# One batch of the head made ahead of the other: order of loads, transposes, keys and first queries in a fused attention and expert kernel

**Trace summary.** How to read it: one execution, slowest core, us unless ns; L and a number is a source line. 1 busy time by engine, 2 the same in 40 slices (tenths; PEclk the granted TensorE clock), 3 DMA queues, 4 the chain that set the end, 5 groups by cost and what they waited for, 6 DMA issues and landing times.

```text
span 300.8 us, 5302 instructions
## 1 busy us (share of the span) xinstructions
PE 287.7 (96%) x1864; PEld 235.8 (78%) x1864; DVE 227.8 (76%) x414; ACT 152.0 (51%) x305; POOL 67.6 (22%) x48
## 2 busy tenths in 40 slices
PE   7889999999999999999989899999999999999995
PEld 3657677777777776688778788888888888888895
DVE  2677787878787878654578987877877888877876
ACT  1557677777777778884438222333223332333310
POOL 0700000000000000240020344433444334443420
PEclk9699999999999999999999999999999999999998
DMA  7930211212221140031010555444555455544102
GB/s 242 300 99 3 75 55 58 70 60 66 65 63 46 51 163 0 2 105 52 2 52 2 138 160 173 153 135 159 165 157 144 154 159 171 163 137 160 48 1 70
DMA packets 14434, 30.69 MB, mean 102 GB/s; under 512 B 2192, under 2 KB 2960, under 8 KB 14416
## 3 DMA queue, kind: packets, MB, share of 16 engines
q1 hardware_dynamic: 14416, 30.45, 32.9%
HBM read 29.79 MB, written 0.66 MB: 101 GB/s over the span
## 4 chain that ended last, share of the span: by engine, by line
PE 82%; DVE 8%; ACT 4%; DMA 2%; issue 2%; POOL 1%; SPq 1%; DVEq 0%; POOLq 0%
PE twin L1024 29%; PE twin L1075 14%; PE twin L915 9%; PE twin L902 8%; PE twin L887 5%; PE twin L934 4%; PE twin L888 4%; PE twin L857 4%; DMA ctx_sb<-in_ctx 2%; ACT prob L372 2%; DVE nmax L601 2%; PE twin L825 1%; PE twin L808 1%; DVE Q L549 1%; PE twin L841 1%
## 5 line engine op out<-in xcount | busy, mean ns | idle before, releaser
L297 POOL TENSOR_TENSOR ffn_lo<-ffn_raw,ffn_hi 128x768 fp32r<-128x768 f32 x33 | 60.9, 1847 | 183.5 <-ACT ffn_hi L332 183.5
L476 ACT ACTIVATE probT<-twin 128x512 f32<-128x512 f32 x32 | 19.1, 598 | 80.5 <-PE twin L1024 80.5
L1024 PE MATMUL twin<-nT_hi,ffn_hi 128*128 128x512 f32 (+1 forms) x144 | 54.5, 378 | 0.0
L1024 PE MATMUL twin<-nT_hi,ffn_lo 128*128 128x512 f32 (+1 forms) x144 | 54.2, 377 | 0.0
L1024 PE MATMUL twin<-nT_lo,ffn_hi 128*128 128x512 f32 (+1 forms) x144 | 54.2, 376 | 0.0
L1075 PE MATMUL twin<-ffn_hi,Q 128*128 128x256 f32 x264 | 51.7, 280 | 0.8 <-DVE Q L746 0.8
L739 DVE TENSOR_TENSOR prob<-probT 128x512 f32<-128x512 f32 x29 | 45.5, 1569 | 2.2
L601 DVE TENSOR_REDUCE nmax<-twin 128x2 f32<-128x1024 f32 x32 | 39.1, 1221 | 9.4 <-PE twin L888 8.7
L332 ACT ACTIVATE probT<-twin 128x1024 f32<-128x1024 f32 x32 | 33.0, 1031 | 26.0 <-PE twin L902 25.8
L372 ACT ACTIVATE prob<-twin,nmax 128x512 f32<-128x512 f32 x64 | 43.4, 689 | 5.3 <-DVE nmax L601 5.3
L1075 PEld LDWEIGHTS twin<-ffn_hi,Q 128*128 128x128 f32 x264 | 42.5, 188 | 2.7 <-DVE Q L746 1.0
(11 more groups left out here) (116 smaller groups left out, 387.2 us busy)
## 6 DMA issues: line engine op xcount, KB each, us to landing
ffn_raw<-in_w_experts SPq DMA_DIRECT2D x33, 384.0 KB, 3.5
probT<-routed SPq DMA_DIRECT2D x60, 128.0 KB, 2.8
raw_a<-in_w_fold_a SPq DMA_DIRECT2D x8, 320.0 KB, 4.1
raw_b<-in_w_fold_b SPq DMA_DIRECT2D x8, 320.0 KB, 3.3
ffn_raw<-in_w_fold_r SPq DMA_DIRECT2D x8, 288.0 KB, 3.9
x_sb<-in_x SPq DMA_DIRECT2D x2, 256.0 KB, 4.8
result<-normed SPq DMA_DIRECT2D x4, 128.0 KB, 1.8
con<-in_consts SPq DMA_DIRECT2D x1, 352.0 KB, 5.9
```

The source lines that it names most:

```text
L297: nc.gpsimd.tensor_tensor(ffn_lo[slot][:, :], ffn_raw[slot][:, :], ffn_hi[slot][:, :].bitcast(F32), ALU.subtract).then_inc(s["w_lo"], 1)
L1024: last = mm(dst[:, cols], w, y[:, c, cols], start=(n == 0), stop=(n == 3 * NC - 1))
```

**Timings so far.**

| | before |
|---|---|
| median of 3 runs | 302.03 us (301.11 to 302.24) |
| the profiled execution's own time | 302.55 us |
| its span in the trace | 300.8 us |
| TensorE matmuls busy | 287.7 us (96%) |
| VectorE busy | 227.8 us (76%) |
| ScalarE busy | 152.0 us (51%) |
| GpSimd busy | 67.6 us (22%) |
| the chain that ended last, by engine | PE 82%, DVE 8%, ACT 4%, DMA 2%, issue 2%, POOL 1%, SPq 1% |
| granted TensorE clock, mean of the span | 0.986 |

**Reference program.**

```python
def _L0_xattn_ref(hidden_q, kv_c, Wq, w_kc_q, w_kc_kv, W_qr, W_kr, Wo):
    # hidden_q = layernorm(x): 2 x 256 x 256; kv_c = ctx_512: 2 x 512 x 64; 16 heads
    q_hk = (hidden_q @ Wq.T).reshape(b, s, H, K)
    q_big = jnp.einsum('bshk,hkq->bshq', q_hk, w_kc_q)
    kv_rope = kv_c * cos[None] + _rotate_half(kv_c) * sin[None]
    q_r = jnp.einsum('bshq,hqr->bhsr', q_big, W_qr)
    k_r = jnp.einsum('bld,hdr->bhlr', kv_rope, W_kr)
    attn = jax.nn.softmax(jnp.einsum('bhsr,bhlr->bhsl', q_r, k_r), axis=-1)
    ctx_c = jnp.einsum('bhsl,bld->bhsd', attn, kv_rope)
    ctx_lat = jnp.einsum('bhsd,hkd->bshk', ctx_c, w_kc_kv)
    return ctx_lat.reshape(b, s, H * K) @ Wo.T
...
x = x + jnp.tanh(g_xattn[0]) * _L0_xattn_ref(_layernorm(x), ctx_512, ...)
x = x + jnp.tanh(g_ffn[0]) * _L0_ffn_ref(_layernorm(x), ...)   # 64 experts, top 8, one shared expert
```

**Patch.** The constants are loaded first, then the context and the x of batch 0, then the first fold weights, then x and context of batch 1; the context has one semaphore for each batch. On TensorE the rows of batch 0 (four 128x128 transposes into one bank) and the keys of batch 0 are transposed, then the queries of batch 0 alone are made (256 columns), and the scores of unit 0 start. The rows and keys of batch 1 are transposed behind the scores of unit 0, and the queries of batch 1 are made behind the scores of unit 1. The splits of rows are done by batch (128x512) in place of by tile (128x256, four of each). The first copies of rT and F move from VectorE to ScalarE, the load of the Exp table moves to behind the first splits, and `fold_hi(1)` and `fold_lo(1)` move from unit 1 to unit 2. Ten matmuls on zeros stand at the start in place of eight.

```diff
--- before.py
+++ after.py
@@ -143,14 +143,19 @@
         t_bank = (0, 2, 6, 7)
         tail_gate_bank, tail_up_bank = (0, 4), (2, 5)
         key_bank = (4, 5)
+        x_bank = (0, 4)
+
+        def of_batch(nT, b):
+
+            return nT[:, :, b * S:(b + 1) * S].rearrange("p c (t n) -> p c t n", t=NS)
         ln2_groups = (range(0, NS), range(NS, NS + 1), range(NS + 1, NT))
 
 
-        names = """zeros_made ctx_loaded con_loaded small_loaded out_stored
+        names = """zeros_made con_loaded small_loaded out_stored
             stat1 mv1 sd1 rstd1 norm1 xT1 xhi1 xlo1
             rope_part rope_done kT_made k_hi k_lo
             rT_made rT_copied F_made F_copied A_made A_hi_made A_lo_made B_made B_hi B_lo
-            q_made q_hi q_lo scored max_made exp_made inv_made normalised transposed probT_copied
+            q0_made q0_hi q0_lo q_made q_hi q_lo scored max_made exp_made inv_made normalised transposed probT_copied
             attended ctx_hi ctx_lo gain_done
             out_made x1_made stat2 mv2 sd2 rstd2 norm2 xT2 xhi2 xlo2
             gate_hi gate_lo logitT_made logitT_copied z_made shared_e_made shared_d_made shared_g_made
@@ -161,6 +166,7 @@
             tail_gate tail_up tail_silu tail_gu tail_weighted tail_hi tail_ready tail_down""".split()
         s = {n: sem(n) for n in names}
         x_loaded = [sem(f"x_loaded{b}") for b in range(B)]
+        ctx_loaded = [sem(f"ctx_loaded{b}") for b in range(B)]
         w_rows_loaded = [sem(f"w_rows_loaded{i}") for i in range(RING)]
         ffn_loaded = [sem(f"ffn_loaded{i}") for i in range(RING)]
         raw_r_loaded = [sem(f"raw_r_loaded{i}") for i in range(SLOTS)]
@@ -228,13 +234,20 @@
                     sp.wait_ge(s["B_made"], f - SLOTS + 1)
                 sp.dma_start(raw_b[f % SLOTS][:, :], w_fold_b[f, :, :]).then_inc(raw_b_loaded[f % SLOTS], 16)
 
+            def load_x(b):
+                rows = slice(b * NS, (b + 1) * NS)
+                sp.dma_start(x_sb[:, rows, :], x[:, rows, :]).then_inc(x_loaded[b], 16)
+
+            def load_ctx(b):
+                sp.dma_start(ctx_sb[:, b, :, :], ctx[:, b, :, :]).then_inc(ctx_loaded[b], 16)
+
+            sp.dma_start(con[:, :], consts).then_inc(s["con_loaded"], 16)
+            load_ctx(0)
+            load_x(0)
             load_r(0)
             load_a(0)
-            for b in range(B):
-                rows = slice(b * NS, (b + 1) * NS)
-                sp.dma_start(x_sb[:, rows, :], x[:, rows, :]).then_inc(x_loaded[b], 16)
-            sp.dma_start(con[:, :], consts).then_inc(s["con_loaded"], 16)
-            sp.dma_start(ctx_sb[:, :, :, :], ctx).then_inc(s["ctx_loaded"], 16)
+            load_x(1)
+            load_ctx(1)
             for f in range(1, SLOTS):
                 load_r(f)
                 load_a(f)
@@ -301,9 +314,9 @@
             half = DC // 2
             add, mult, combine = ALU.add, ALU.mult, nc.gpsimd.tensor_tensor
             pool.wait_ge(s["con_loaded"], 16)
-            pool.wait_ge(s["ctx_loaded"], 16)
             for b in range(B):
                 rows = slice(b * NL, (b + 1) * NL)
+                pool.wait_ge(ctx_loaded[b], 16)
                 combine(rot[:, rows, 0:half], ctx_sb[:, b, :, half:DC], sin[:, :, 0:half],
                         mult).then_inc(s["rope_part"], 1)
                 combine(rot[:, rows, half:DC], ctx_sb[:, b, :, 0:half], sin[:, :, half:DC],
@@ -332,13 +345,28 @@
                 nc.scalar.activation(dst, src, ACT.Copy).then_inc(s[done], 1)
 
 
-            for b in range(B):
+            def deviation1(b):
                 rows = slice(b * NS, (b + 1) * NS)
                 act.wait_ge(s["mv1"], (b + 1) * NS)
                 nc.scalar.activation(stdev[:, rows], meanvar[:, rows, 1], ACT.Sqrt,
                                      bias=eps[:, 0:1]).then_inc(s["sd1"], 1)
 
-            act.preload_act_table(ACT.Exp)
+            def copy_rT(f):
+                act.wait_ge(s["rT_made"], f + 1)
+                copy(rT[:, :], bank[fold_bank(f)][:, 0:HK], "rT_copied")
+
+            def copy_F(f):
+                act.wait_ge(s["F_made"], f + 1)
+                copy(foldF[:, :], bank[fold_bank(f)][:, HK:HK + 2 * DC], "F_copied")
+
+            def split_batch_hi(b):
+                act.wait_ge(s["xT1"], b + 1)
+                copy(of_batch(nT_hi, b), bank[x_bank[b]][:, :].rearrange("p (t c n) -> p c t n", t=NS, c=NC), "xhi1")
+
+            def q0_hi(b, h):
+                act.wait_ge(s["q0_made"], b + 1)
+                cols = slice(b * S, (b + 1) * S)
+                copy(Q[0][h][0:DC, cols], bank[Q_BANK][DC * h:DC * h + DC, cols], "q0_hi")
 
             def fold_hi(f):
 
@@ -359,7 +387,7 @@
                 copy(K_hi[:, b, :], bank[key_bank[b]][:, :], "k_hi")
 
             def q_hi(t, h):
-                act.wait_ge(s["q_made"], t + 1)
+                act.wait_ge(s["q_made"], t)
                 copy(Q[t % 2][h][0:DC, :], bank[Q_BANK][DC * h:DC * h + DC, :], "q_hi")
 
             def exponentials(k):
@@ -391,12 +419,18 @@
                 nc.scalar.activation(pick[slot][:, :].rearrange("p (e n) -> p e n", e=2),
                                      src.unsqueeze(2).to_broadcast([P, 2, EI]), ACT.Copy).then_inc(s["pick_made"], 1)
 
+            deviation1(0)
+            copy_rT(0)
+            copy_F(0)
+            split_batch_hi(0)
             fold_hi(0)
-            for tt in range(NT):
-                split_nT_hi(tt, tt, "xT1", "xhi1")
+            deviation1(1)
             K_split_hi(0)
-            q_hi(0, 0)
-            q_hi(0, 1)
+            q0_hi(0, 0)
+            q0_hi(0, 1)
+            copy_rT(1)
+            act.preload_act_table(ACT.Exp)
+            split_batch_hi(1)
             K_split_hi(1)
 
             for k in range(ALL):
@@ -404,6 +438,10 @@
                 if u == 0 and EARLY <= t + 1 < HP:
                     fold_hi(t + 1)
                 if k == 1:
+                    copy_F(1)
+                    q0_hi(1, 0)
+                    q0_hi(1, 1)
+                if k == 2:
                     fold_hi(1)
                 if k == UNITS:
                     fold_hi(2)
@@ -545,7 +583,7 @@
                                 A_hi[f % SLOTS][:, :, :].bitcast(F32), ALU.subtract).then_inc(s["A_lo_made"], 1)
 
             def q_lo(t, h):
-                hold("q_hi", 2 * t + h + 1)
+                hold("q_hi", 2 * (t - 1) + h + 1)
                 v.tensor_tensor(Q[t % 2][h][DC:P, :], bank[Q_BANK][DC * h:DC * h + DC, :],
                                 Q[t % 2][h][0:DC, :].bitcast(F32), ALU.subtract).then_inc(s["q_lo"], 1)
 
@@ -577,24 +615,28 @@
                     v.tensor_scalar(normed[:, tt, :], src[:, tt, :], meanvar[:, tt, 0:1], rstd[:, tt:tt + 1],
                                     ALU.subtract, ALU.mult).then_inc(s[f"norm{k}"], 1)
 
-            copy_rT(0)
+            def split_batch_lo(b):
+                hold("xhi1", b + 1)
+                v.tensor_tensor(of_batch(nT_lo, b), bank[x_bank[b]][:, :].rearrange("p (t c n) -> p c t n", t=NS, c=NC),
+                                of_batch(nT_hi, b).bitcast(F32), ALU.subtract).then_inc(s["xlo1"], 1)
+
+            def q0_lo(b, h):
+                hold("q0_hi", 2 * b + h + 1)
+                cols = slice(b * S, (b + 1) * S)
+                v.tensor_tensor(Q[0][h][DC:P, cols], bank[Q_BANK][DC * h:DC * h + DC, cols],
+                                Q[0][h][0:DC, cols].bitcast(F32), ALU.subtract).then_inc(s["q0_lo"], 1)
+
             dve.wait_ge(x_loaded[0], 16)
             variances(x_sb, range(0, NS), 1)
-            copy_F(0)
+            normed_rows(x_sb, 0, range(0, NS), 1)
             dve.wait_ge(x_loaded[1], 16)
             variances(x_sb, range(NS, NT), 1)
-            normed_rows(x_sb, 0, range(0, NS), 1)
+            split_batch_lo(0)
+            fold_lo(0)
+            K_split_lo(0)
+            q0_lo(0, 0)
             normed_rows(x_sb, 1, range(NS, NT), 1)
-            for tt in range(NT):
-                split_nT_lo(tt, tt, "xhi1", "xlo1")
-                if tt == 1:
-                    fold_lo(0)
-            K_split_lo(0)
-            q_lo(0, 0)
-            q_lo(0, 1)
-            copy_rT(1)
-            K_split_lo(1)
-
+            q0_lo(0, 1)
 
             def row_max(k):
                 hold("scored", k + 1)
@@ -630,8 +672,12 @@
                     ctx_split_lo(t - 1, 1)
                 row_max(k)
                 if k == 0:
-                    copy_F(1)
+                    split_batch_lo(1)
+                    K_split_lo(1)
                 if k == 1:
+                    q0_lo(1, 0)
+                    q0_lo(1, 1)
+                if k == 2:
                     fold_lo(1)
                 if u == 2 and t and t + 1 < HP:
                     q_lo(t + 1, 0)
@@ -800,7 +846,7 @@
                 if f:
                     hold("A_lo_made", f)
                 if f >= EARLY:
-                    hold("q_lo", NQ * (f - 1 + 1))
+                    hold("q_lo", NQ * (f - 1))
                 for c in range(2):
```

(54 more changed lines are left out.)

**After the run.** Run time went up by 0.79%.

The changed kernel takes 304.28 us (median of 8 runs, 303.05 to 305.63) against 302.24 us for the kernel before (median of 8 runs, 301.11 to 303.25). The ratio is 1.0079, with a 95% interval of 1.0049 to 1.0109: slower by 0.8%. The profiled execution took 303.8 us with a span of 302.0 us, against 302.55 us and a span of 300.8 us.

The account below looks back on a forecast made before the run. The prediction took the kernel to wait for data up to the first scores, with TensorE nearly full from unit 2 on. Its terms, -1.9 + 2.0 + 0.9 - 0.5 = +0.5 us on 302.0, gave 302.5 us, range 300.0 to 304.2.

Parts of the forecast that it names:

- The first scores sooner by 1.9 us: At the head, before unit 0: the new load order starts the first scores at 15.8 us against 17.74, 1.9 us gained.
- the fold of A would be the path in place of the context: At the head: context lands at 5.3 us, fold weights at 7.1, so folding and splitting A, then half of Q, set the path.
- The cost up to the third unit: Between first scores and unit 2: batch 1 transposes, other half of Q, splits; unit 2 at 22.0 us against 21.91, +2.0 us.
- The second queries behind the row maximum: At unit 2: second A's low part waits behind the 1.22 us row maximum; second queries at 25.1 us against 24.17, 0.9 lost.
- Half a microsecond taken back in idle time of TensorE: Behind the start of the second queries: some 0.5 us of TensorE idle time can take back lost time, -0.5 us.
- The clock as the way to a slower end: At the head: clock may stay at 1.2 GHz through batch 1 transposes, about 2 us more, 304.5 us; chance of slower 0.21.

**Why the prediction was wrong in its size, and right in where the loss stands.**

The prediction was 302.5 us, half a microsecond over the kernel before and within 0.5%, with a range of 300.0 to 304.2. Measured were 304.28 us against 302.24, 2.04 us more and outside the range.

**The main cause.** The change takes work that stood ahead of the first scores and puts it between the first units (a unit is the scores of 256 rows), where it lies on the path just as before, and it puts one step of the next pair of heads behind a long operation. That step is the low part of the folded weight matrix A of the second pair, which its queries ("the second queries") need. From the first scores to the second queries the changed kernel takes 8.57 us, the kernel before 6.43: 2.14 us lost, against 0.86 us gained ahead of the first scores.

Of the 2.14 us, 1.28 stand ahead of the third unit (5.45 us from the first scores, for 4.17). They are read from the timeline and not isolated by a run: the transposes of rows and keys and the other half of the queries of batch 1 make TensorE busy for 1.68 us more, and 0.40 us of that fell into its old idle time. The other 0.86 us are the low part of A, which VectorE made behind the 1.23 us row maximum of the third unit while TensorE waited 0.87 us. That this piece is real is shown from both sides: with the low part alone moved ahead of the row maximum, the 8.57 us became 7.47; with the split of the second A alone moved a unit later in the kernel before, its way from the first scores to the second queries grew by 0.63 us and its span by 0.7 us.

**The sum, step by step.** The prediction added -1.9 us (first scores sooner), +2.0 (work up to the third unit), +0.9 (second queries behind the row maximum) and -0.5 (taken back in idle time), together +0.5. The two profiled executions show -0.86, +1.28, +0.86 and -0.08, together +1.2 us, which is the difference of their spans. The medians differ by 0.8 us more than that; the paragraph on the clock comes back to it.

**The first scores sooner by 1.9 us.** This term was mis-sized, and it is the largest error. The prediction put the first scores at 15.8 us; they started at 16.88, a gain of 0.86 us. The direction was right, and so was the step that the fold of A would be the path in place of the context. Of the 1.1 us, 0.6 are the fold weights, which landed at 7.7 us and not at the estimated 7.1. The rest is the way from there to the first scores, 9.15 us where the prediction left 8.7. Most of the fold and the transposes of batch 0 in it went at 1.2 GHz: the eight last matmuls of the fold took 1.97 us, where the same eight took 1.10 in the kernel before. With five more matmuls on zeros at the start the clock stayed up, this way took 7.19 us, and the first scores started at 14.93 us.

**The cost up to the third unit.** Predicted were 2.0 us, measured 1.28. The third unit was put at 22.0 us and started at 22.33; that it came so near is luck, since two errors, a late start and too high a cost, nearly cancelled.

**The second queries behind the row maximum.** Predicted at 25.1 us and 0.9 us lost by this step, measured at 25.45 and 0.86 us lost. Mechanism and size were right.

**Half a microsecond taken back in idle time of TensorE.** This step failed. From the second queries to the end it took 276.55 us, before 276.63, and between 276.48 and 276.63 in all eight profiled executions, whose second queries start anywhere from 22.05 to 26.35 us. What is late there is late at the end. The prediction had seen idle time on TensorE and had counted it as slack. No later wait took the delay up; that they all wait for things that are late themselves is the likely reason, not traced wait by wait.

**The clock as the way to a slower end.** The prediction named it as a rival, with 304.5 us, by a clock that stays at 1.2 GHz through the first scores and the transposes of batch 1. The time is near the measured one, but by coincidence: the clock was back at 2.4 GHz at about 15.4 us, ahead of the first scores, and stayed there until TensorE's last matmul. The low clock cost time ahead of the first scores, in both kernels. In the two profiled executions, before and changed, the granted clock from 8 to 16 us was the same 0.57. Equal shares need not cost the same, as different work stood there, so the better sign is in the executions with little or no recorded low clock: the changed kernel with fifteen matmuls on zeros has six at 1.00 (median 302.10 us), the kernel before on the same chip six at 0.998 or more (300.62 us). The changed order is 1.5 us slower there too, so the low clock is not what makes the main loss.

It does differ from one execution to the next. Of 46 executions of the kernel before, 9 had a mean clock of 0.998 or more (median 300.88 us), 26 of 0.992 to 0.994 (301.69 us), and 11 of 0.989 or less (302.80 us). Of 14 of the changed kernel, 11 had 0.989 or less (303.87 us) and none 0.992 to 0.994. Among the executions with the lowest clock the difference is thus 1.07 us, near that of the traces, and by these counts the rest of the 2.04 us would be that the changed kernel falls to the low clock more often. A likely reason is that its head waits for weights with nothing to do: TensorE stood 2.27 us before the first fold. With five more matmuls on zeros 6 of 10 executions kept a mean clock of 1.00, and the ratio to the kernel before went from 1.008 to 1.0044. The wait is not the whole reason, since the clock of the kernel before fell as well, at about 9 us, and its TensorE had not stood longer than 0.7 us since its first matmul. The Trainium skill, in "TensorE: Matmul & The Clock Gate", section "What's actually happening", says that the idle state is the throttled one, and that the same kernel ramps differently from run to run. By that rule, the traces agree: the clock levels are 0.50 and 1.00, and the kernel before alone shows means from 0.983 to 1.00.

**Both together.** With the low part ahead of the row maximum and with the fifteen matmuls on zeros, the kernel took 300.88 us, 0.9971 of the kernel before (0.9948 to 0.9993), and 3.1 us less than the changed kernel on the same chip. So with these two edits the loss is gone. The comparison favours the edited kernel by its clock, as 9 of its 12 executions had a mean clock of 1.00, and the kernel before was not run with fifteen. At a mean clock of 1.00 the two are nearly level, 300.68 us (nine executions) for 300.89 (three). The work of batch 1 between the units (1.28 us) stays, and the earlier first scores pay for it.

**The old load order gives nothing back.** With the first fold weights loaded ahead of x again and all else of the change left, the kernel took 305.08 us: the first product of the fold was done at 6.5 us, but ScalarE could copy it only at 9.25, behind a deviation that waited for x and its variances. The Trainium skill, in "PSUM — Partial Sum Buffer", section "Engine vs sequencer instructions", calls the queues of ScalarE, VectorE and GpSimd strict FIFO; the trace agrees, with a copy that was ready at 6.5 us and started at 9.25. What the late weights alone cost is open, as the old order was not run with these copies on VectorE.

**What stays open.** Three executions of the changed kernel have a recorded mean clock of 1.00 and are among its slower ones (304.76 to 305.51 us), and so is one of the kernel with the low part ahead (304.75 us). No profile of such an execution was taken. The Trainium skill, in "TensorE: Matmul & The Clock Gate", section "Seeing it yourself", warns that the recorded clock events have been unreliable. The traces show two limits of the recorded mean. It reads 1.00 at the start of every profiled execution, while in the changed kernel nine matmuls on zeros (512 columns each) took 3.86 us there, 0.43 us each; later in the head of the kernel with fifteen, seven of the same took 1.67 us. So a clock that was low from the start may be recorded as 1.00, and that could be the case of the three. And it counts the end: in the kernel before it is 0.50 in the last 0.8 us, after the last matmul. How the extra cost splits over executions is therefore known by medians and not by traces.

**What to carry to other kernels.**

A head that is made in halves gains only what doesn't come back between the first steps of the loop: measure from the first step of the loop to the first instruction from which the rest has a fixed length (here the queries of the second pair of heads, 276.5 us before the end), and count the whole way. Count idle time behind that instruction as slack only if some wait there would really end no later: here none of it took up any delay. When a small operation moves to another step of an engine's list, look at what it now stands behind: 0.41 us of work behind a 1.23 us reduction made TensorE wait 0.87 us. And where a change makes TensorE wait longer for its first real operands, price the matmuls behind the wait at the low clock too (1.97 us for 1.10 here), and try more work ahead of the wait. Give the kernel before the same extra work when the two are compared.

**What the runs showed of the hardware that was not expected.**

Five more matmuls on zeros at the start went with another clock in the next 7 us of the profiled executions: the granted clock from 8 to 16 us was 1.00 for 0.57, though TensorE still stood for 1.71 us in between. In the time up to the first scores that was worth 1.95 us. The fifteen took 4.83 us in one profiled execution and 6.01 us in another, where ten took 4.26, so what the five add is not fixed. Of the 22 executions with fifteen, 15 had a mean clock of 1.00. Of the 30 with ten it was 5, and four of these were among the slower ones of their kernel.

The column of the granted clock reads 1.00 at the start, while matmuls of 512 columns took 0.43 us each there and about 0.24 us each a few microseconds later (seven in 1.67 us). The durations tell the level of the clock there, and the column does not.

The same kernel differs between executions by more than half of what the change cost: the kernel before ran in 300.34 to 303.46 us over 46 executions, and the 11 with the lowest mean clock (0.989 or less) had a median 1.9 us above that of the 9 at 0.998 or more.
